# Expert masks from DMA-spread one-hot rows, applied before the leaky relu, in a two-layer transformer kernel

## What was changed

For groups 1 to 3 the one-hot rows no longer pass through TensorE. The sync queue issues eight DMAs a group, each of which copies one row of `ohT` (512 tokens, bf16) to 64 partitions of `row_mask`, which lies in the buffer `sign` of the attention stage before. For these 12 units VectorE multiplies the expansion in PSUM by the mask, then forms max(0.5 y, y) in a second operation; ScalarE makes no relu, and squares with scale 1. Group 0 stays as it was. The stores of the output are issued by the same queue behind these copies. The logits of the last group, their choice, transposes and copy move to an earlier unit.

```diff
--- before.py
+++ after.py
@@ -191,6 +191,7 @@
         onehot = sb("onehot", [P, T, EXPERTS], BF16)
         ohT = sb("ohT", [EXPERTS, S], BF16)
 
+        row_mask = sign[:, :, :, :].rearrange("p u e s -> p (u e) s")
         relu_h = [scores[:, 0, i * C:(i + 1) * C] for i in range(3)]
         lrelu2 = [scores[:, 0, 3 * C:4 * C], scores[:, 1, 0:C]]
         picked = [scores[:, 1, i * C:(i + 1) * C] for i in range(1, 4)]
@@ -293,6 +294,7 @@
         act_ready = sem("act_ready")
         moe_psum = sem("moe_psum")
         out_ready = sem("out_ready")
+        mask_ready = [sem(f"mask_ready{g}") for g in range(1, G)]
         stored = sem("stored")
 
 
@@ -387,6 +389,13 @@
             sp.wait_ge(consts_ready, 1)
             for u in range(2):
                 sp.dma_start(w3s[u * H2:(u + 1) * H2, u * H3:(u + 1) * H3], cn_w3).then_inc(ld_ffn0, 16)
+            for g in range(1, G):
+                sp.wait_ge(ohT_ready, (1, 2, 3)[g - 1])
+                for c in range(TPC):
+                    for u in range(2):
+                        sp.dma_start(row_mask[u * 64:(u + 1) * 64, c, g * C:(g + 1) * C],
+                                     ohT[2 * c + u:2 * c + u + 1, g * C:(g + 1) * C].unsqueeze(1).to_broadcast([1, 64, C]))\
+                          .then_inc(mask_ready[g - 1], 16)
             for g in range(G):
                 sp.wait_ge(out_ready, g + 1)
                 sp.dma_start(out_t[:, g * TPC:(g + 1) * TPC, :],
@@ -750,15 +759,16 @@
                 act.wait_ge(picked_ready, n + 1)
                 if n >= 2 * TPC:
                     act.wait_ge(moe_psum, n - 2 * TPC + 1)
-                nc.scalar.activation(act2[:, n // TPC % 2, n % TPC, :], picked[n % 3], ACT.Square, scale=0.5)\
+                nc.scalar.activation(act2[:, n // TPC % 2, n % TPC, :], picked[n % 3], ACT.Square,
+                                     scale=0.5 if n < TPC else 1.0)\
                   .then_inc(act_ready, 1)
 
             for n in range(G * TPC):
-                if n >= 2:
+                if 2 <= n < TPC:
                     relu(n)
-                if n == 5:
+                if n == 4:
                     last_affine(G - 1)
-                if n == 10:
+                if n == 8:
                     fetch_onehot(2)
                 if n >= 1:
                     square(n - 1)
@@ -1164,6 +1174,16 @@
             lrelu_double(1)
             pick_rows(0)
 
+            def mask_rows(n):
+                g, c = n // TPC, n % TPC
+                dve.wait_ge(mask_ready[g - 1], 16 * EXPERTS)
+                dve.wait_ge(fc_psum, n + 1)
+                link(nc.vector.tensor_tensor(lrelu2[n % 2], bank[FC_BANK[n % 3]], row_mask[:, c, g * C:(g + 1) * C],
+                                             ALU.mult))
+                dve.wait_ge(act_ready, n - 2)
+                nc.vector.scalar_tensor_tensor(out=picked[n % 3], in0=lrelu2[n % 2], scalar=0.5, in1=lrelu2[n % 2],
+                                               op0=ALU.mult, op1=ALU.max).then_inc(picked_ready, 1)
+
             def last_stats():
                 add_attention(T - 1, TPC - 1)
                 dve.wait_ge(attn1_added, T)
@@ -1186,15 +1206,17 @@
             for g in range(G):
                 for c in range(TPC):
                     n = g * TPC + c
-                    if n >= 2:
+                    if 2 <= n < TPC:
                         lrelu_double(n)
-                    if n >= 1:
+                    if 1 <= n < TPC:
                         pick_rows(n)
+                    if n >= TPC:
+                        mask_rows(n)
                     if n == 1:
                         last_stats()
                     if n == 2:
                         last_norm(G - 1)
-                    if n == 8:
+                    if n == 6:
                         choose(1, T - TPC, T)
                     if c == 3 and g >= 1:
                         add_experts(g - 1)
@@ -1598,13 +1620,11 @@
             pe.wait_ge(ohT_ready, 2)
             N = G * TPC
             for n in range(N):
-                if n == 6:
+                if n == 5:
                     logits(G - 1).then_inc(lg_psum, 1)
-                if n == 10:
+                if n == 8:
                     turn_onehot(2)
-                if n == N - TPC:
-                    pe.wait_ge(ohT_ready, 3)
-                if n >= 1:
+                if 1 <= n < TPC:
                     pick(n)
                 if n >= 3:
                     contract(n - 3)
```

## The program it belongs to

```python
logits = jnp.einsum('bsd,ed->bse', jax.lax.stop_gradient(x), w_router)
weights = jax.nn.softmax(logits, axis=-1)
indices = jnp.argmax(weights, axis=-1)
onehot = jax.nn.one_hot(indices, NUM_EXPERTS, dtype=x.dtype)
h = jnp.einsum('bsd,ehd->bseh', x, w_fc)
h = jnp.where(h >= 0, h, 0.5 * h)
h = h * h
out = jnp.einsum('bseh,edh,bse->bsd', h, w_proj, onehot)
```

## The kernel as it stood

| | before |
|---|---|
| median of 3 runs | 380.05 us (376.93 to 380.06) |
| time of the profiled execution | 376.94 us |
| its span | 375.0 us |
| TensorE clock granted | 0.995 of full speed |
| PE busy | 345.5 us (92%) |
| DVE busy | 291.2 us (78%) |
| ACT busy | 230.7 us (62%) |
| PE share of the chain that ended last | 78% |

### One profiled run, no edit

How to read it: one execution, slowest core, us unless ns; L and a number is a source line. 1 busy time by engine, 2 the same in 40 slices (tenths; PEclk the granted TensorE clock), 3 DMA queues, 4 the chain that set the end, 5 groups by cost and what they waited for, 6 DMA issues and landing times.

```text
span 375.0 us, 5747 instructions
## 1 busy us (share of the span) xinstructions
PE 345.5 (92%) x2019; PEld 245.0 (65%) x2019; DVE 291.2 (78%) x637; ACT 230.7 (62%) x323; POOL 66.6 (18%) x108
## 2 busy tenths in 40 slices
PE   0899999999998786997979999999999999999996
PEld 0576868778783221594437777777777778885655
DVE  3759787677754499775699999899989998639763
ACT  1354434334307655656597888888888888655461
POOL 3470010010001000047022300403242214001000
PEclk9999999999999999999998999999999999999999
DMA  6500000000000000000000000000000000000101
GB/s 186 146 3 2 0 3 1 2 0 2 0 2 0 1 0 0 2 1 2 0 0 2 1 0 2 0 0 0 0 0 0 0 0 2 0 3 0 30 28 56
DMA packets 10100, 4.43 MB, mean 12 GB/s; under 512 B 4056, under 2 KB 9952, under 8 KB 10080
## 3 DMA queue, kind: packets, MB, share of 16 engines
q1 hardware_dynamic: 9360, 4.10, 4.0%
q10 hardware_dynamic: 720, 0.07, 0.1%
HBM read 3.12 MB, written 1.05 MB: 11 GB/s over the span
## 4 chain that ended last, share of the span: by engine, by line
PE 78%; DVE 11%; ACT 7%; issue 2%; DMA 1%; POOL 0%; DVEq 0%
PE b L1505 15%; PE sc L1487 13%; PE b L1298 8%; PE turn L1496 7%; PE sc L1273 7%; PE sc L1546 3%; PE turn L1563 2%; PE b L1563 2%; DVE nrm L801 2%; PE turn L1285 2%; PE b L1285 2%; DVE band L983 1%; PE turn L1246 1%; PE b L1546 1%; DVE st L788 1%
## 5 line engine op out<-in xcount | busy, mean ns | idle before, releaser
L1505 PE MATMUL b<-v,pT 128*128 128x128 f32 x512 | 63.4, 278 | 0.0
L1505 PEld LDWEIGHTS b<-v,pT 128*128 128x128 f32 x512 | 60.8, 195 | 0.6 <-issue 0.5
L1046 DVE TENSOR_SCALAR band<-scores 128x2048 uint8<-128x2048 f32 (+1 forms) x51 | 57.0, 1172 | 1.3 <-ACT scores L650 1.3
L1487 PE MATMUL sc<-ybuf,qbuf 128*128 128x512 f32 x120 | 54.0, 592 | 0.0
L650 ACT ACTIVATE scores<-sc 128x1024 f32<-128x1024 f32 x32 | 32.6, 1024 | 18.9 <-PE sc L1487 15.9
L1496 PEld LDWEIGHTS turn<-ident,probs 128*128 128x128 f32 x256 | 30.0, 144 | 11.9 <-issue 7.4
L1298 PE MATMUL b<-v,pT 128*128 128x128 f32 x272 | 36.3, 280 | 1.0 <-DVE pT L897 0.9
L1496 PE MATMUL turn<-ident,probs 128*128 128x128 f32 x256 | 34.1, 277 | 3.2 <-ACT pT L704 1.6
L1487 PEld LDWEIGHTS sc<-ybuf,qbuf 128*128 128x128 f32 x120 | 21.8, 190 | 22.5 <-issue 22.5
L1098 DVE CUSTOM_DVE_ANT_0 probs<-mult,scores 128x2048 f32<-128x2048 uint8 x16 | 36.4, 2274 | 0.0
L704 ACT ACTIVATE pT<-turn 128x1024 f32<-128x1024 f32 x32 | 32.7, 1022 | 6.0 <-PE turn L1496 6.0
(11 more groups left out here) (268 smaller groups left out, 601.3 us busy)
## 6 DMA issues: line engine op xcount, KB each, us to landing
xres<-in_L_attn_x SPq DMA_DIRECT2D x4, 256.0 KB, 7.4
out<-xres SPq DMA_DIRECT2D x4, 256.0 KB, 2.3
wmod<-in_L_wmod SPq DMA_DIRECT2D x2, 192.0 KB, 5.3
wmod<-in_L_wmod SPq DMA_DIRECT2D x1, 384.0 KB, 7.5
wfc_raw<-in_L_ffn_w_fc SPq DMA_DIRECT2D x4, 64.0 KB
wpr_raw<-in_L_ffn_w_proj SPq DMA_DIRECT2D x1, 256.0 KB
wqkv<-in_L_attn_W_qkv SPq DMA_DIRECT2D x1, 192.0 KB, 4.4
wqkv_raw<-in_L_attn_Wq SPq DMA_DIRECT2D x1, 64.0 KB, 3.3
```

Of the source, the lines that this page charges most:

```text
L1046: last = nc.vector.tensor_scalar(steps8[:, k, a:b], scores[:, u, a:b], BAND_EDGES[k] / SCALE1, float(BAND_FLIPS[k]), ALU.is_ge, ALU.mult)
L1487: last = mm(bank[c], qbuf[:, u, :], kT[:, c * C:(c + 1) * C], start=True, stop=True)
L1505: last = mm(bank[6 + u][:, 0:P], pT[:, k // TPC, k % TPC, :], v[:, k, :], start=(k == 0), stop=(k == T - 1))
```

## Timing with the edit

Slower: a run takes 5.7% more time than it did.

| | before | after |
|---|---|---|
| median | 379.06 us (6 runs, 376.93 to 380.06) | 399.64 us (6 runs, 397.38 to 401.27) |
| ratio to before | | 1.0567 (95% interval 1.0527 to 1.0606) |
| profiled execution | 376.94 us | 399.9 us |
| its span | 375.0 us | 397.7 us |
| TensorE clock granted, mean | 0.995 | 0.966 |

What follows compares the result with a forecast made beforehand. TensorE was taken to bound the expert stage: 12 x 0.32 = 3.8 us saved, 0.2 us of waits back, net 3.6 us. From 380.05 that gives 376.4, from 376.93 it gives 373.3; forecast 375.7 us, range 372.9 to 377.6.

Steps and rivals of the forecast that it cites:

- the price of the copies: Spreading DMAs, groups 1 to 3: eight issues at 0.44 us are 3.5 us, each copy landing 2.9 us after issue.
- the first step: Expert stage: TensorE sets the pace at 2.27 us a unit; 12 spreading products of 0.32 us removed save 3.8 us.
- VectorE and ScalarE fit into TensorE's time: Last 12 units: VectorE's two operations, some 1.4 us, fit into TensorE's 1.95 us a unit; ScalarE loses its relu.
- The last group is ready near 352: Last group's one-hot rows in SBUF near 352, copies landed about 358.5, needed at 360.6: two microseconds left.
- The way to slower that was named: 24 single-partition copies one after another at 2.9 us, 70 us to about 403, units 12 to 15 behind: about 415 us.
- Slower by over 1%: Whole kernel: the outcome slower than before by over 1%, given a chance of 0.05.

## Review

### Why the prediction was wrong

The prediction said 375.7 us, within 372.9 to 377.6; the kernel took 399.64 us, 5.7% more than before.

**Main cause.** Each of the 24 copies reads its 64 packets of 1 KB out of a single SBUF partition. That took 2.1 us a copy on average (64 KB, 31 GB/s) instead of the 0.4 to 0.6 us at which copies can be issued, and the masks of each group arrived too late. The step of the prediction that failed is the price of the copies: it gave them the landing time of one row read from DRAM, 2.9 us, and let them overlap freely, so that a group of eight would be there 6.4 us after it was ready. The first group took 19.6 us, and the last 21.0 us, 5.5 us of them behind the copies of the group before. With the same copies read from 64 partitions the kernel took 372.4 us, with the rows bounced through DRAM 373.4 us; with 64 different addresses of one partition it took 395.6 us. The share of the DMA engines says the same per packet. The queue's line in the kernel before is:

```profile
q1 hardware_dynamic: 9360, 4.10, 4.0%
```

The copies added (13.4% of 397.7 us - 4.0% of 375.0 us) x 16 = 613 us of engine time for 24 x 64 = 1536 packets, 0.40 us a packet. Read from 64 partitions it was (5.8% of 370.9 us - 4.0% of 375.0 us) x 16 = 104 us, 0.07 us a packet.

The Trainium skill, "SBUF — State Buffer", section "Door 1: The DMA port swizzle", says that DMA bandwidth depends on how many of SBUF's 16 ports the partitions of a transfer reach, and gives 27.6 GB/s measured for partitions 0 to 3, which share one port. This case agrees on the reading side: over stretches such as 335 to 340 and 370 to 375 us the changed kernel's DMA moved 26 GB/s, and its mean of 31 GB/s, above the page's figure, comes from short bursts in between.

The bursts tell something about partition and port. The 24 copies read the partitions 0 to 7 one after another, three times over. The GB/s of the changed kernel from 334 to 374 us, in slices of 1 us:

```profile
GB/s 0 20 29 22 28 31 22 38 24 27 42 66 26 25 25 26 32 36 42 63 29 26 25 29 27 25 79 32 24 30 25 28 42 27 79 27 29 25 28 23
```

The source partition changes with every copy, but the rate jumps only near 345, 353 (it rises from 350 on), 360 and 368 us. Added up, the slices before each jump hold about 4.3, 8.6, 12 and 16.4 copies of 64 KB, so a jump comes only where the source moves from partitions 0 to 3 on to 4 to 7, or back. At the steps in between (0 to 1, 1 to 2, 2 to 3) nothing is freed. So the trace speaks for a limit that four neighbouring partitions have in common, and not for one of each partition. No run tried it by itself: every copy read either one partition or 64, and the order of the rows was never changed.

**Where the 21 us went.** The page's span grew by 22.7 us (between the medians it is 20.6 us, as the profiled execution before was one of the quick ones). From the first spreading product to the last contraction the kernel before needed 371.60 - 333.65 = 38.0 us, the changed one 394.25 - 335.04 = 59.2 us, 21.3 us more:

- Waits: TensorE stood 19.1 us (7.7 + 6.6 + 4.8) behind the masking of the first unit of each of the three groups.
- Clock and new start: behind each wait the granted clock was low for some us (0.50, 0.66 and 0.50 over the 5 us stretches in which TensorE began again). The stretch from 355.44 to 362.65 took 7.21 us for three expansions and two contractions, which take 3 x 0.86 + 2 x 0.89 = 4.36 us at full clock: 2.85 us lost. The other two stretches, worked out the same way, lost 1.8 us (5.27 against 3.50 us) and 2.85 us (8.19 against 0.86 + 0.89 + 3.59 us). Together 7.5 us. Not all of it is the clock: behind a wait of 0.2 us, at full clock, an expansion took 1.13 us and not 0.86 us in the kernel without the copies, so a new start costs some 0.3 us of each.
- Gain: without copies and waits the last contraction ended at 366.17 instead of 371.60, so the rest of the change gave 5.4 us.

19.1 + 7.5 - 5.4 = 21.2 us. The rest of the span's 22.7 us is a start of the unit loop that is 1.4 us later in this execution, ahead of anything that the change touches.

**Step by step.** The end of the unit loop in the kernel before, where four contractions follow each other, bears on the first step (start, us, what):

```profile
367.82 3.78 PE b L1563 x32
```

1. TensorE sets the pace, and 12 spreading products of 0.32 us come off: this held, but the term was too small. A unit fell from 2.27 to 1.75 us, 0.52 us each: the product's 0.32 us, and 0.20 us by which the contraction behind it was longer (1.09 against 0.89 us), as its first weight load wasn't under way early: without the product the load began 0.43 us ahead of the contraction, behind the product it began with it. That is 12 x 0.52 = 6.2 us, of which 0.8 us came back. The rows before couldn't show the 0.20 us directly, since each contraction in them but those at the very end stood behind a spreading product; the last four contractions, 3.78 us for 32 products or 0.95 us for eight, were the hint.
2. VectorE and ScalarE fit into TensorE's time: this held. Two operations of 0.69 us a unit are less than 1.75 us, and with no copies TensorE waited 0.2 us in the loop.
3. The copies land 2.9 us after issue, a group's eight in 3.5 + 2.9 = 6.4 us: this is the step that failed. The first group was forecast to land at 340 and landed at 353.9, which cost the first and longest wait. The last group took 21.0 us from ready to landed, 5.5 us of them behind the copies of the group before. The 2.9 us was read off a single 64 KB row spread from DRAM, and given to eight that follow each other out of SBUF. What didn't carry over is the source (a single partition against DRAM), and with it the free overlap, as a landing time says what one copy waits and not at what rate copies pass. Where the rows came from DRAM the form of the sum held: the eight issues took 4.9 us and not 3.5 us, and the group was there 7.2 us after the first of them.
4. The last group is ready near 352: this held where the copies weren't late. With the rows bounced through DRAM the queue took them up at 351.97. In the changed kernel the waits ahead had moved it to 363.6.
5. The way to slower that was named, 24 copies one after another at 2.9 us each, was the one that came about, at 2.1 us each: 24 copies in 50.2 us, where 70 us were named. Slower by over 1% got 5 in 100. Nothing in the profile before had priced an SBUF source or the repeated read of one partition, so it deserved much more.
6. The half clock behind the waits wasn't in any sum. With the new start it made each of the three waits 1.8 to 2.9 us dearer.

### What to carry to other kernels

A DMA that spreads one SBUF row over many partitions was bound here by where the row lies: 26 GB/s for long stretches and 31 GB/s on average, with 16 DMA engines busy at it. With the row put in DRAM first, the same copies landed in 2.6 us instead of 8.2 us and each group paid 1.3 to 1.9 us for the detour; the kernel was then about 1% faster than the one before, and not 5.7% slower. Taking the rows in an order that alternates between partitions 0 to 3 and 4 to 7 may help too, by the bursts above; it was not tried. Price a batch of copies by the rate at which they pass, from a source of the same kind, and not by the landing time of one; where no row shows such a source, the slow case is a main case. And price a small operation on TensorE together with the weight load behind it: here 0.32 us of product cost 0.52 us.

### What was unexpected of the hardware

- Going from one source partition to the next gave no relief within partitions 0 to 3 or 4 to 7 (20 to 32 GB/s in most 1 us slices); only the step from one four to the other did, with slices of 63 to 79 GB/s.
- The DMA engines' busy share says nothing about bytes: 0.74 to 0.84 busy at 26 to 40 GB/s from one partition at a time, against 0.68 busy at 196 GB/s in the first 10 us of the kernel before. A packet of 1 KB took 0.40 us of engine time out of one partition and 0.07 us out of many.
- The queue was held by the slow copies: after the first few, most issues took about 2 to 2.5 us instead of 0.60 us (the median with good sources), and the stores of the output, which stand behind them in the same queue, were first issued at 378.5 us instead of 351.6 us. In this kernel the end still hung on the contractions.
- Idle stretches of 7.7 and 6.6 us were followed by a granted clock of 0.50 (1.2 GHz) that about doubled the length of the next operations (expansion 2.08 us, against 0.86 us in the running loop and 1.13 us behind a short wait at full clock; contraction 1.71 against 0.89 us); behind the one of 4.8 us it was 0.66 on average over 5 us.
